# Macaron attention block: loads of positions spread over the first steps, last stores on two queues, v of one more block in the prologue

### What is the reference?

```python
x = x + 0.5 * ffn(layernorm(x))          # ffn: FP4-quantised gate/up/down, silu
x = x + attention(layernorm(x))
x = x + 0.5 * ffn(layernorm(x))

def attention(X):
    ctx = X @ We.T                        # 4096 x 32, "positions"
    influence = einsum('bqe,bke->bqk', ctx, ctx)
    Q, K, V = heads(Wq), heads(Wk), heads(Wv)
    scores = einsum('bhqd,bhkd->bhqk', Q, K) * SCALE + 0.1 * influence[:, None]
    return einsum('bhqk,bhkd->bhqd', softmax(scores), V) ... @ Wo.T
```

### What was edited?

KEPT goes from 4 to 5: the turned input of a fifth block lies in the SBUF of the low keys of head 0 (`key_b0`), which is loaded once its v is made, and its v is made first. The high parts of block 7 are stored from ScalarE's queue. Of the four pieces of head 0's first keys, two are loaded in the projection instead of three. The positions of queries 2 to 7 and the keys and positions of head 1 are loaded block by block in steps 0 to 5.

```diff
-KEPT = 4
+KEPT, IN_AT = 5, 4
@@ projection, SyncE
+                        if b < NQB - 1:
+                            store(sp, b, slot, "hi")
+                        store(sp, b, slot, "lo")
...
-                    if b >= 2 and b % 2 == 0:
+                    if b in (2, 4):
@@ projection, ScalarE
                         act.activation(s_hi[n][:, slot, :], out_ps[:, bank, :], ACT.Copy, scale=scale).then_inc(hi_ready, 1)
+                        if b == NQB - 1:
+                            act.wait_ge(hi_ready, NS * b + i + 1)
+                            store(act, b, slot, "hi")
@@ attention
-        prologue = [(0, q, r, kb) for q in range(QT) for kb in range(PIECES - 1) for r in range(2)] + [(0, q, r, PIECES - 1) for q in range(QT) for r in range(2)]
+        prologue = [(0, q, r, kb) for q in range(QT) for kb in range(PIECES - 2) for r in range(2)]
+        FIRST_USE = [len(prologue), len(prologue) + QT * 2]
+        prologue += [(0, q, r, kb) for kb in range(PIECES - 2, PIECES) for q in range(QT) for r in range(2)]
...
+        def load_positions_of_block(eng, t):
+
             for r in range(2):
-                eng.dma_start(query_a[half_rows(r, 0, DE), cols].bitcast(F32), scratch["c_query"][0:DE, cols]).then_inc(loaded, 16)
+                eng.dma_start(query_a[half_rows(r, 0, DE), tokens(t)].bitcast(F32), scratch["c_query"][0:DE, tokens(t)]).then_inc(qc_loaded[t % 2], 16)
+                load_query_c(eng, tokens(t), r, qc_loaded[t % 2])
...
+        LATE_BLOCKS = sorted(range(NQB - KEPT, NQB), key=lambda b: b % KEPT < IN_AT)
@@ attention, GpSimd
-                for n in range(2):
+                for n in (1, 0):
+                    if n == 0:
+                        pool.wait_ge(late_v, QT // 2)
                     for r in range(2):
                         link(pool.memset(key_b[n][half_rows(r, M_ROW, 1), :].bitcast(F32), 1.0))
@@ attention, SyncE
-                for r in range(2):
-                    first.load_keys(sp, PIECES - 1, r)
+                for j in range(PIECES - 2, PIECES):
+                    for r in range(2):
+                        first.load_keys(sp, j, r)
                 load_queries_b(0)
+                sp.wait_ge(late_v, QT // 2)
                 for piece in range(2, KEY_PIECES):
                     load_keys(0, 0, piece)
                 load_max(0, 0)
+                sp.wait_ge(m_loaded[0], M_DMAS)
                 load_heads_queries(sp, 2, qa_loaded)
-                for piece in range(KEY_PIECES):
-                    load_keys(1, 1, piece)
+                load_positions_of_block(sp, 2)
...
                     if within(s + 3):
                         load_heads_queries(sp, s + 3, qa_loaded)
+                    if s + 3 < NQB:
+                        load_positions_of_block(sp, s + 3)
...
-                    if 0 < after < H - 1:
+                    if 0 <= after < H - 1:
                         load_keys((after + 1) % 2, after + 1, piece)
+                    if s in (2, 3):
+                        load_positions(sp, key_a[1], 0, 0, DE, s - 2, c_loaded[1])
@@ attention, ScalarE
-                for n in range(3, LATE):
+                for n in range(LATE):
                     late_copy(n)
-                load_positions(key_a[1], 0, 0, DE, c_loaded[1])
-                load_query_positions(act, rest, qc_loaded[1])
-                load_query_c(rest, qc_loaded[1])
+                    if n < 2:
+                        for r in range(2):
+                            load_positions(act, key_c, n * DE, (1 - n) * DE, DE, r, c_loaded[0])
+                    elif n == 2:
+                        for r in range(2):
+                            load_query_c(act, slice(0, 2 * QB), r, first_qc)
```

More of the change, by code:

```diff
@@ L774, in __init__, with blocks_of @@
         self.key_a, self.query_a, self.scratch = key_a, query_a, scratch
-        parts = turned_x[:, :].rearrange("p (b part k t) -> p b part k t", b=KEPT, part=2, k=KD)
-        self.xt_hi, self.xt_lo = [[parts[:, n, part, :, :] for n in range(KEPT)] for part in range(2)]
+        blocks = [parts for tensor in turned_x for parts in self.blocks_of(tensor)]
+        self.xt_hi, self.xt_lo = [[parts[:, part, :, :] for parts in blocks] for part in range(2)]
         self.keys_loaded, self.queries_loaded = [sem(f"first_keys{j}") for j in range(PIECES)], [sem(f"first_queries{t}") for t in range(2)]
+    def blocks_of(self, tensor):
+        size = 2 * KD * QB
+        parts = tensor[:, :].rearrange("p (b part k t) -> p b part k t", part=2, k=KD, t=QB)
+        return [parts[:, n] for n in range(tensor.shape[1] // size)]
     def load_key_positions(self, eng, j, r):
@@ L826, in projection_phase, with store @@
             OUT.append(OUT[-1] + len(PROD) + (len(V_BANKS) if b < NQB - KEPT else 0))
+        def store(eng, b, slot, part):
+            n, cols = b % 2, slice(b * QB, (b + 1) * QB)
+            rows = (s_hi if part == "hi" else s_lo)[n][:, slot, :].bitcast(F32)
+            if slot < 4:
+                place = int((part == "lo") == (slot >= 2))
+                dst = scratch["qk"[slot // 2]][slot % 2 * P:(slot % 2 + 1) * P, place, cols]
+            else:
+                place = int(part == "lo")
+                dst, rows = scratch["c_key" if slot == 4 else "c_query"][place * DE:(place + 1) * DE, cols], rows[0:DE, :]
+            eng.dma_start(dst, rows).then_inc(saved[n], 16)
         with nc.Block() as block:
@@ L831, in body @@
                 def body(b, n):
-                    cols = slice(b * QB, (b + 1) * QB)
                     for slot in range(NS):
@@ L1117, in load_heads_queries, with load_positions, load_query_c @@
                 eng.dma_start(query_a[half_rows(r, DE, DK), tokens(s)].bitcast(F32), scratch["q"][channels(s // NQB), 1, tokens(s)]).then_inc(loaded[s % 2], 16)
-        def load_query_positions(eng, cols, loaded):
+        def load_positions(eng, buffer, start, row, count, r, loaded):
+            eng.dma_start(in_blocks(buffer[half_rows(r, start, count), :]), every_other(scratch["c_key"][row:row + count, :], r)).then_inc(loaded, 16)
+        def load_query_c(eng, cols, r, loaded):
+            eng.dma_start(query_c[half_rows(r, 0, HALF), cols].bitcast(F32), scratch["c_query"][:, cols]).then_inc(loaded, 16)
+        def load_positions_of_block(eng, t):
             for r in range(2):
-                eng.dma_start(query_a[half_rows(r, 0, DE), cols].bitcast(F32), scratch["c_query"][0:DE, cols]).then_inc(loaded, 16)
+                eng.dma_start(query_a[half_rows(r, 0, DE), tokens(t)].bitcast(F32), scratch["c_query"][0:DE, tokens(t)]).then_inc(qc_loaded[t % 2], 16)
+                load_query_c(eng, tokens(t), r, qc_loaded[t % 2])
         filled, v_filled = sem("filled"), sem("v_filled")
@@ L1126, in attention_phase @@
         qa_loaded, qb_loaded, m_loaded = [[sem(f"{name}_loaded{n}") for n in range(2)] for name in ("qa", "qb", "m")]
-        qc_loaded = [sem(f"qc_loaded{n}") for n in range(2)]
+        qc_loaded, first_qc = [sem(f"qc_loaded{n}") for n in range(2)], sem("first_qc")
         late_v, late_copied = sem("late_v"), sem("late_copied")
@@ L1136, in attention_phase @@
         C_DMAS, K_DMAS, KB_DMAS, QA_DMAS, QB_DMAS, M_DMAS = [16 * 4, 16 * 2], 16 * 2, 16 * 2, 16 * 2, 16 * 2, 16 * 2 * QT
-        QC_DMAS = [16 * 2, 16 * 4]
+        FIRST_QC, QC_DMAS = 16 * 2, 16 * 4
         LATE = KEPT * QT // 2
+        LATE_BLOCKS = sorted(range(NQB - KEPT, NQB), key=lambda b: b % KEPT < IN_AT)
         V_AFTER = [2 * i + 1 for i in range(LATE)]
@@ L1274, in first_v @@
                 def first_v(n):
-                    b, two = NQB - KEPT + n // (QT // 2), n % (QT // 2)
+                    b, two = LATE_BLOCKS[n // (QT // 2)], n % (QT // 2)
                     if n >= len(v_banks):
@@ L1322, in _ @@
                 pe.sem_inc(pv_done, V_LEAD)
-                for j in range(PIECES - 1):
+                for j in range(PIECES - 2):
                     pe.wait_ge(first.keys_loaded[j], first.KEY_DMAS)
@@ L1328, in _ @@
                 for i in range(0, UNITS + AHEAD, 2):
-                    if prologue[i][3] == PIECES - 1 and i < UNITS - KB + 2:
-                        pe.wait_ge(first.keys_loaded[PIECES - 1], first.KEY_DMAS)
+                    if i in FIRST_USE:
+                        pe.wait_ge(first.keys_loaded[prologue[i][3]], first.KEY_DMAS)
                     first_scores(i)
@@ L1335, in _ @@
                 pe.wait_ge(late_copied, LATE)
-                for n in range(2):
-                    pe.wait_ge(c_loaded[n], C_DMAS[n])
-                pe.wait_ge(qc_loaded[0], QC_DMAS[0])
+                pe.wait_ge(c_loaded[0], C_DMAS[0])
+                pe.wait_ge(first_qc, FIRST_QC)
                 pe.wait_ge(filled, 4)
@@ L1350, in body @@
                         t, keys = (s + 1, 1 - kp if ends == 1 else kp) if unit < UNITS else (s + 2, 1 - kp if ends <= 2 else kp)
-                        if s == 0 and unit == UNITS:
```

(29 more changed lines are left out.)

### Where does the old version spend its time?

The page is one execution under the profiler, slowest core; times in us unless marked ns, Lnnn a source line. Parts: engine busy times, 40 slices in busy tenths (PEclk is TensorE's granted clock), DMA queues, the critical chain, the costliest instruction groups (busy, mean ns, idle before and its releaser), DMA issues. The chain is left out here.

```text
span 3781.3 us, 73582 instructions
## 1 busy us (share of the span) xinstructions
PE 3653.6 (97%) x28132; PEld 2487.0 (66%) x28132; DVE 3115.4 (82%) x5241; ACT 2531.6 (67%) x4814; POOL 1105.7 (29%) x905
## 2 busy tenths in 40 slices
PE   4998799999999999999999999999999999999799
PEld 3997566666666666666666666666666666665698
DVE  7996688888888888888888888888888888885798
ACT  4664377666677666677666677666677766666465
POOL 4990122222222222222222222222222222222697
PEclk8999899999999999999999999999999999999899
DMA  3004500101010101010100000000000000012000
GB/s 132 18 20 166 122 12 13 21 13 21 13 21 13 21 13 20 12 21 12 21 13 19 15 18 16 18 16 18 15 18 16 18 16 18 16 24 67 30 19 23
DMA packets 244573, 105.74 MB, mean 28 GB/s; under 512 B 172480, under 2 KB 215904, under 8 KB 243040
## 3 DMA queue, kind: packets, MB, share of 16 engines
q1 hardware_dynamic: 239248, 95.77, 10.6%
q10 hardware_dynamic: 5008, 5.67, 0.6%
HBM read 63.80 MB, written 32.51 MB: 25 GB/s over the span
## 5 line engine op out<-in xcount | busy, mean ns | idle before, releaser
L1438 DVE TENSOR_REDUCE tops<-coarse 128x1 f32<-128x512 f32 x4048 | 2475.5, 683 | 495.0 <-PE coarse L1288 494.9
L1427 ACT ACTIVATE x_all<-fine 128x512 f32<-128x512 f32 x4096 | 2061.6, 625 | 803.9 <-PE fine L1309 803.9
L1309 PE MATMUL fine<-query_a,key_a 48*128 48x512 f32 x4096 | 1577.8, 427 | 0.3
L1309 PE MATMUL fine<-area,key_b 33*128 33x512 f32 x4096 | 1496.5, 393 | 8.2 <-DMA area<-neg_max 8.2
L1309 PE MATMUL fine<-query_c,area 64*128 64x512 f32 x4096 | 1496.4, 394 | 0.0
L1288 PE MATMUL coarse<-key_a,query_a 48*128 48x512 f32 x4078 | 1432.2, 419 | 14.4 <-PEq L828 9.3
L1288 PEld LDWEIGHTS coarse<-key_a,query_a 48*128 48x128 f32 x4078 | 717.8, 186 | 506.3 <-issue 224.1
L1318 PE MATMUL o_ps<-x_all,vh 128*32 128x512 f32 x8192 | 984.7, 598 | 0.0
L1309 PEld LDWEIGHTS fine<-area,key_b 33*128 33x128 f32 x4096 | 764.6, 187 | 77.0 <-DMA area<-neg_max 8.9
L1309 PEld LDWEIGHTS fine<-query_a,key_a 48*128 48x128 f32 x4096 | 753.2, 184 | 71.8 <-ACT x_all L1427 10.2
L1309 PEld LDWEIGHTS fine<-query_c,area 64*128 64x128 f32 x4096 | 757.7, 186 | 38.7
(11 more groups left out here) (190 smaller groups left out, 2868.8 us busy)
## 6 DMA issues: line engine op xcount, KB each, us to landing
area<-scratch_q SPq DMA_DIRECT2D x256, 64.0 KB, 2.0
area<-neg_max SPq DMA_DIRECT2D x1024, 0.5 KB, 2.0
query_a<-scratch_q SPq DMA_DIRECT2D x256, 32.0 KB, 1.8
key_b<-scratch_k SPq DMA_DIRECT2D x32, 256.0 KB, 3.5
x_all<-in_L_attn_X SPq DMA_DIRECT2D x4, 1024.0 KB, 12.5
spilled_x<-x_all SPq DMA_DIRECT2D x32, 128.0 KB, 1.7
scratch_q<-p_s_lo SPq DMA_DIRECT2D x16, 256.0 KB, 2.0
scratch_q<-p_s_hi SPq DMA_DIRECT2D x16, 256.0 KB, 2.3
```

The costliest lines, as they stand in the source:

```text
L1309: return pe.matmul(fine[i % 2][:, r, :], keys, query, start=at == 0, stop=at == CHUNKS - 1)
L1427: act.activation(probs[:, i % RING, r, :], fine[i % 2][:, r, :], ACT.Exp).then_inc(probs_ready, 1)
L1438: dve.tensor_reduce(tops[n][:, idx // KB, idx % KB:idx % KB + 1], bank, AX.X, ALU.max).then_inc(tops_ready, 1)
```

### How fast was the old version?

| | before |
|---|---|
| time, median of 3 runs | 3784.58 us (3782.84 to 3784.65) |
| profiled execution, its own time | 3783.17 us |
| its span in the profile | 3781.3 us |
| TensorE (PE) busy | 3653.6 us, 97% |
| VectorE (DVE) busy | 3115.4 us, 82% |
| ScalarE (ACT) busy | 2531.6 us, 67% |
| mean granted clock of TensorE | 0.986 |
| a row of maxima, issue to landing, median | 2.0 us |
| start to start of two v products (128x256) | 0.12 us |

### What happened to the run time?

Run time stayed within half a per cent, down by 0.34%.

The changed kernel takes 3771.74 us (median of 8 runs, 3767.20 to 3774.82) against 3784.60 us for the kernel before, measured beside it (8 runs, 3782.84 to 3786.75). The ratio is 0.9966 with a 95% interval of 0.9955 to 0.9976: 12.9 us less.

The account below looks back on a forecast made before the run. The prediction took TensorE as the main loop's limit, its work there unchanged, so gains come from the way there: 2.8 - 1.0 + 2.5 + 8.2 = 12.5 us; 3784.6 - 12.5 = 3772 us, between 3767 and 3777.

Parts of the forecast that it names:

- The wait for the maxima: Step 0: the first low product waits 8.19 us for the maxima; without the bulk loads they land before wanted, gaining 8.2 us.
- The rival that it named: Step 0: maxima stay late behind key loads, backlog eats the projection's gain; some 3 us won, 3781 us; within 0.2%, chance 0.09.
- v of one more block out of the projection: Projection, bound by TensorE: moving one more block's v out takes away 24 products at 0.12 us, 2.8 us gained.
- The same v in the prologue: Prologue: the 24 products come back, but VectorE is the limit there, so at most 1 us shows as cost.
- The boundary: Projection to attention: four loads and six stores leave SyncE's queue; 2.5 us gained, cut from 4 us for a growing backlog.

### Why was the prediction right, and where a term of it was off?

The prediction said 3772 us, between 3767 and 3777; the measured time is 3771.74. It was a sum of four terms. The main cause of the gain is that the eight small rows of maxima no longer land behind bulk loads: 8.6 of the 14.2 us by which the two traces differ.

- **The wait for the maxima, 8.2 us: right, and the main cause of the gain.** The step was that the first low product stands still for 8.19 us because the eight small rows of maxima land late beside bulk loads, and that they land in time without these. In the changed kernel the rows take 2.0 us instead of 14.6, the wait is gone, and the first exponential comes 11.4 us after the reduction instead of 20.05: 8.6 us. With the position and key loads of the kernel before left in bulk, but issued after the maxima have landed and all from SyncE's queue, the median fell by 9.1 us, from 3784.60 to 3775.54 (3.0 to 10.2 us by the interval). With the position loads put back just ahead of the maxima in the changed kernel the wait came back as 6.4 us and the median rose to 3779.50. The prediction spoke of "the bulk loads" as one: the position loads make most of it, since with only the loads behind the rows held back, mainly the keys of head 1, 6.5 us of the wait stayed and no time was won (3786.3 against 3785.07 us). The rival that it named, that the maxima stay late behind head 0's key loads, which now wait for the first v, did not come: these were issued from 396.97 us, 15 us ahead of the rows.
- **v of one more block out of the projection, 2.8 us: right.** The stretch from its first normalised row to its last product fell from 80.33 to 77.62 us, 2.7 us, and the means of four traces with four late blocks and four with five differ by as much (80.9 and 78.3). With the fifth block alone put back it was 81.6 us. The times of that kernel (3771.30 us) and of the changed one do not tell them apart, as their runs spread by some 7 us; this term rests on the traces.
- **The same v in the prologue, at most 1 us back: right, 0.2 us.** From TensorE's start to the reduction of block 0's maxima 22.28 us go by instead of 22.08 (in all traces 22.1 to 22.9 with four late blocks, 22.3 to 22.8 with five). VectorE is busy for 10.00 of 10 us there in both kernels, and the products fit between its reductions.
- **The boundary, 2.5 us: too large, and for a reason that did not hold.** TensorE's wait fell from 9.35 to 7.74 us, 1.6 us. The step that failed took the 4 us by which SyncE's issue lags behind the last low part and cut them down for a backlog that would grow when the blocks before come sooner. The lag did fall, from 3.9 to 1.2 us, and there was no grown backlog: with v of only four blocks late the wait is 7.5 us, the same. But what lies between the last issue and TensorE's start grew from 2.7 to 3.8 us. With all stores of the last block on one queue again the lag is 2.0 us and the wait 7.9 us, within the 7.4 to 7.9 us of the traces with two queues, so the second queue gives 0.2 us or nothing. The rest seems to come with the other part, the four loads taken out from between the last two blocks' stores. It was not tried alone, and three traces of the old boundary (9.3, 9.3 and 8.5 us) are themselves 0.8 us apart. But in all three the DMA engines fall to a half and less of their time while and just after SyncE issues these loads (from 384.5 to 387.2 us in the kernel before, which has them full again until 392 us); without the loads there is no such dip, with one queue or two, and the stores are out by 388.4 us (389.3 with one queue). A store that is issued sooner still then waits in the engines instead of in the queue. That part is argued, not shown.

The terms sum to 12.5 us and the medians moved by 12.9, but the two profiled executions differ by 14.2 us: 12.8 in the four terms together, 2.1 in the main loop, which the prediction left as it was, 0.9 ahead of the projection and in step 0, and -1.5 in the last phases (rounded).

That the forecast met the median within 0.3 us is in part luck. The boundary was taken 0.9 us too high and the cost in the prologue 0.8 us too high, and the two cancel; the 2.1 us of the main loop had no term. And no run took 3772 us: the median is the middle between two groups of runs, at 3767 to 3769.5 and at 3774 to 3775. Both lie inside the stated range.

### What carries over to other kernels?

A transfer of half a kilobyte that something waits for has to be kept clear of bulk loads, also of loads on another queue: issue the bulk after the small one has landed, and look for the first place where it is wanted. Here the order, with not a byte less and nothing split, gave 9.1 us in the median (3 to 10 us by the interval). Before an issue queue is relieved, look at the share of the DMA engines in that window: where they are nearly full, an earlier issue lands hardly earlier. Where they dip while the queue issues something that nobody needs yet, moving that away looks like the better change.

### What did the runs show of the hardware?

**A small transfer waits for bulk loads of another queue.** With the position loads on ScalarE's queue issued from 418.5 to 422.7 us and the rows of maxima on SyncE's from 419.9 to 425.0, the rows took 12.7 us in the median, with nothing else behind them on their queue until they had landed; without the bulk 2.0 us. The transfers of that window (40 slices of half a microsecond, busy tenths) end near 434.5 us:

```profile
DMA  0000499996989588969797979899995430000000
```

and SyncE saw the rows landed at 437.1. The Trainium skill, "DMA: Bandwidth & Descriptors", section "Queues, rings and completion order", says that a transfer's semaphore increment lands only after every earlier write from that DMA engine, across its queues. The trace agrees as far as it goes: no wait for the rows was over before the bulk issued ahead of them had drained, and with most of the bulk issued behind them the wait was over at 426.0 us, while the engines still worked at loads issued later. The same section says that an engine takes turns between the queues packet by packet; that too would slow rows that are cut into many small pieces (1152 packets for the eight), and no run here separates the two.

**The clock in step 0 differs from run to run.** TensorE's granted clock falls to 1.2 GHz in the last microseconds of the prologue, when TensorE only keeps pace with VectorE and stands idle between pairs of products (busy for 1.3 and 0.5 us of the two stretches of 2 us from 416 to 420 us in the changed kernel), and comes back at different times. In the changed kernel and in the one with its last stores on one queue, which runs the same instructions there, the windows are (length; busy us and count of PE, PEld, DVE, ACT, POOL; clock, DMA share, GB/s):

```profile
420.00:430.00 10.00, 7.98 (x48) 6.40 (x50) 7.60 (x13) 5.19 (x10) 0.00 (x0) 0.70 0.41 106
430.00:440.00 10.00, 10.00 (x84) 5.83 (x80) 8.81 (x16) 7.21 (x15) 0.00 (x0) 1.00 0.07 2
```

```profile
420.00:430.00 10.00, 6.92 (x32) 5.72 (x34) 6.92 (x12) 3.27 (x7) 0.00 (x0) 0.57 0.41 105
430.00:440.00 10.00, 10.00 (x48) 7.37 (x50) 6.54 (x11) 5.62 (x11) 0.00 (x0) 0.50 0.01 2
440.00:450.00 10.00, 10.00 (x77) 6.16 (x69) 6.79 (x12) 5.39 (x11) 0.00 (x0) 0.91 0.06 0
```

From 430 to 440 us the first does 84 products at full clock (2.4 GHz), the second 48 at half. In windows of 2 us TensorE is busy without a gap from 424 us on in both; the clock is back near 426 us in the first and near 442 us in the second. From first exponential to the sums of step 0 they take 28.55 and 34.30 us: 5.75 us, with the clock as the only difference that the windows show. These 5.75 us are the size of the gap between the two groups of times of the changed kernel, and of that between the profiled execution of the second (3772.70 us) and its other three (3766.57 to 3768.76). That this stretch makes the two groups is a guess from the sizes and not shown, as there is no trace of the same kernel from both, and the kernel with both loads behind the maxima was in its lower group with a step 0 of 32.2 us.

**The main loop itself became shorter.** From the sums of step 0 to those of step 127 the traces of the kernel before and its two variants take 3027.4 us each, those of the changed kernel and its variants 3023.2 to 3025.3. The loop's products are the same, the wait lists are nearly so, and no run was aimed at it: the cause is open.
